# Expert rows turned two slots ahead, their rounding placed behind the turned gelu, and more unread matmuls in attention

### Which function is being tuned?

```python
x = x + 0.5 * ffn(layernorm(x), Wg, bg, W1, b1, W2, b2, gamma, beta)
x = x + attention(layernorm(x), w_q, w_k, w_v, w_o)      # 16 heads of 8, rope
x = x + 0.5 * ffn(layernorm(x), ...)                     # the same weights

def ffn(x, ...):                                         # 8 experts, hidden 512
    logits = x @ Wg + bg
    top2_vals, top2_idx = top_k(logits, 2)
    scores = softmax(top2_vals)
    h = gelu(x @ W1[e] + b1[e])                          # for the two chosen e
    y = h @ W2[e] + b2[e]
    return layer_norm(x + sum(scores * y), gamma, beta)
```

### Which lines change?

Rows are turned two slots ahead instead of one, except around the slot at which the second part of the schedule comes in (`EARLY`); `bx` becomes double-buffered. ScalarE's and VectorE's split of the rows moves behind the split of the turned gelu, and `pick` behind both. The ones for the bias no longer travel in the rows: they are set once in partition 127 of `bx`, the id takes their column, and a sorted row has 128 words instead of 129. In attention two unread matmuls are put ahead of the swapped projection (`qk_swapped`) from batch 1 on, and in batch 1 two ahead of the output projection.

```diff
-ROW = D + 1
+ROW = D
...
+def rows_in(phase, s):
+    early = EARLY[phase]
+    if s == early - 2:
+        return ()
+    rows = (early, early + 1) if s == early - 1 else (s + 2,)
+    return tuple(i for i in rows if i < SLOTS)
...
-        bx = sb("bx", [P, 2, P], F32R)
+        bx = sb("bx", [P, 2, 2, P], F32R)
...
+            gp.memset(bx_hi.bitcast(F32), 1.0).then_inc(consts_set, 1)
+            gp.memset(bx_lo.bitcast(F32), 0.0).then_inc(consts_set, 1)
... (TensorE, expert slots)
                     if s == 0 and phase == 0:
                         pe.wait_ge(w_split, 5)
                         turn_rows(n0)
+                        turn_rows(n0 + 1)
...
+                    if s == 0 and phase == 1:
+                        turn_rows(n0 + 1)
                     if s < SLOTS:
                         up(n0 + s, experts[s])
-                    if s + 1 < SLOTS:
-                        turn_rows(n0 + s + 1)
+                    for i in rows_in(phase, s)[0:1]:
+                        turn_rows(n0 + i)
...
                         turn_g(n0 + s - 1)
                     if s >= 2:
                         down(n0 + s - 2, experts[s - 2])
+                    for i in rows_in(phase, s)[1:2]:
+                        turn_rows(n0 + i)
... (TensorE, attention)
+                elif b == 1:
+                    scores_owned(b + 1, 5)
+                    keep_busy(2 * (5 % MAX_BUF), 2)
...
                 if project_next:
+                    if b:
+                        scores_owned(b + 1, 6)
+                        keep_busy(2 * (6 % MAX_BUF), 2)
                     qk_swapped(b + 2, p)
... (ScalarE)
             def rows_high(n):
                 act.wait_ge(bx_filled, n + 1)
-                if n >= 1:
-                    act.wait_ge(h_filled, n)
-                act.activation(bx_hi, ps[:, X_BANK, 0:P], ACT.Copy).then_inc(bx_hi_done, 1)
+                if n >= 2:
+                    act.wait_ge(h_filled, n - 1)
+                act.activation(bx_hi[0:P - 1, n % 2, :], ps[0:P - 1, X_BANK, 0:P], ACT.Copy).then_inc(bx_hi_done, 1)
...
                     if s < SLOTS:
                         gelu(n0 + s)
-                    if s + 1 < SLOTS:
+                    if s + 1 == EARLY[phase]:
                         rows_high(n0 + s + 1)
-                        pick(n0 + s + 1)
                     if s >= 1:
                         g_high(n0 + s - 1)
+                    for i in rows_in(phase, s)[-1:]:
+                        rows_high(n0 + i)
+                    if s + 1 < SLOTS:
+                        pick(n0 + s + 1)
... (VectorE)
                 for s in range(SLOTS + 2):
-                    if s + 1 < SLOTS:
+                    if s + 1 == EARLY[phase]:
                         rows_low(n0 + s + 1)
                     if 1 <= s <= SLOTS:
                         g_low(n0 + s - 1)
                     if s >= 2:
                         y_out(n0 + s - 2)
+                    for i in rows_in(phase, s)[-1:]:
+                        rows_low(n0 + i)
```

More of the change, by code:

```diff
@@ L53 @@
 FRONT = GT - 1
-CONSTS_SET = 12
+CONSTS_SET = 13
 SCHED_STEPS = (23, 20, 23, 19)
@@ L252, in build @@
         y_end = stage[:, 4096:6144].rearrange("p (b k t d) -> p b k t d", b=BATCH // 2, k=PICKS, t=BT)
-        bx = sb("bx", [P, 2, P], F32R)
-        bx_hi, bx_lo = bx[:, 0, :], bx[:, 1, :]
+        bx = sb("bx", [P, 2, 2, P], F32R)
+        bx_hi, bx_lo = bx[:, 0, :, :], bx[:, 1, :, :]
         bg_hi = ring_hi[:, 2048:3072].rearrange("p (s c n) -> p s c n", s=2, c=CH)
@@ L488, in second_ids @@
                     gp.wait_ge(scattered[(q - 3) % PAIRS], 16 * 4 * ((q - 3) // PAIRS + 1))
-                gp.tensor_copy(rows2[:, q % 3, :, D:D + 1].bitcast(U32),
+                gp.tensor_copy(rows2[:, q % 3, :, D - 1:D].bitcast(U32),
                                ids_sb[:, 1, 2 * r:2 * r + 2].unsqueeze(2)).then_inc(ids_set, 1)
@@ L521, in scatter_y @@
                 gp.indirect_dma_start(
-                    expert_y, bass.IndirectOffsetOnAxis(ap=x_row(n, slice(D, D + 1)).bitcast(U32), axis=0),
+                    expert_y, bass.IndirectOffsetOnAxis(ap=x_row(n, slice(D - 1, D)).bitcast(U32), axis=0),
                     y_rows[:, n % YB, :], None).then_inc(y_scattered[n % YB], 16)
@@ L599, in _ @@
             gp.memset(order[:, 0, 0:EXPERTS], 0.0).then_inc(consts_set, 1)
-            gp.memset(rows1[:, :, D:D + 1], 1.0).then_inc(consts_set, 1)
+            gp.memset(bx_hi.bitcast(F32), 1.0).then_inc(consts_set, 1)
+            gp.memset(bx_lo.bitcast(F32), 0.0).then_inc(consts_set, 1)
             gp.memset(shift.bitcast(F32), 0.0).then_inc(shift_zeroed, 1)
@@ L765, in up @@
                 lo = w1_lo[:, bass.ds(e, 1), :].rearrange("p a n -> p (a n)")
-                pe.matmul(o, bx_hi, hi, start=True, stop=False)
-                pe.matmul(o, bx_hi, lo, start=False, stop=False)
-                pe.matmul(o, bx_lo, hi, start=False, stop=True).then_inc(h_filled, 1)
+                pe.matmul(o, bx_hi[:, n % 2, :], hi, start=True, stop=False)
+                pe.matmul(o, bx_hi[:, n % 2, :], lo, start=False, stop=False)
+                pe.matmul(o, bx_lo[:, n % 2, :], hi, start=False, stop=True).then_inc(h_filled, 1)
             def turn_g(n):
@@ L1194, in second_rows @@
                 act.wait_ge(ids_set, q + 2)
-                act.activation(rows2[:, q % 3, :, 0:D], rows1[:, 2 * r:2 * r + 2, 1:1 + D], ACT.Copy)\
+                act.activation(rows2[:, q % 3, :, 0:D - 1], rows1[:, 2 * r:2 * r + 2, 1:D], ACT.Copy)\
                     .then_inc(rows2_done, 1)
@@ L1260, in blocks @@
                     rows_high(n0)
+                    rows_high(n0 + 1)
                     pick(n0)
+                else:
+                    rows_high(n0 + 1)
                 for s in range(SLOTS + 1):
@@ L1717, in rows_low @@
                 vec.wait_ge(bx_hi_done, n + 1)
-                vec.tensor_tensor(bx_lo, ps[:, X_BANK, 0:P], bx_hi.bitcast(F32), ALU.subtract)\
+                if n >= 2:
+                    vec.wait_ge(h_filled, n - 1)
+                vec.tensor_tensor(bx_lo[0:P - 1, n % 2, :], ps[0:P - 1, X_BANK, 0:P],
+                                  bx_hi[0:P - 1, n % 2, :].bitcast(F32), ALU.subtract)\
                     .then_inc(bx_lo_done, 1)
@@ L1738, in blocks @@
                 rows_low(n0)
+                rows_low(n0 + 1)
                 for s in range(SLOTS + 2):
-                    if s + 1 < SLOTS:
+                    if s + 1 == EARLY[phase]:
                         rows_low(n0 + s + 1)
@@ L2057, in shape_constants @@
     fill = np.zeros((SROWS, ROW), np.uint32)
-    fill[:, D] = PICKS * TOKENS + np.arange(SROWS)
+    fill[:, D - 1] = PICKS * TOKENS + np.arange(SROWS)
     rank_mats = np.zeros((P, P + EXPERTS + P), np.float32)
```

### Where does the old version spend its time?

How to read it: one execution, slowest core, us unless ns; L and a number is a source line. 1 busy time by engine, 2 the same in 40 slices (tenths; PEclk the granted TensorE clock), 3 DMA queues, 4 the chain that set the end, 5 groups by cost and what they waited for, 6 DMA issues and landing times. The chain is left out here.

```text
span 499.4 us, 10269 instructions
## 1 busy us (share of the span) xinstructions
PE 413.7 (83%) x3166; PEld 326.6 (65%) x3166; DVE 354.9 (71%) x1149; ACT 256.9 (51%) x518; POOL 209.7 (42%) x269
## 2 busy tenths in 40 slices
PE   5754769999899997989888889988988799999910
PEld 4432559888789865666575656655577698888800
DVE  5877244655886878999999999784365655568856
ACT  2512325866466553756566565755544456666500
POOL 4564663785545321120323343143046467435531
PEclk9856867999999997999999999998789789999975
DMA  9611721113111018950000000000112112132331
GB/s 283 255 43 31 219 67 43 54 54 97 49 47 37 23 57 291 296 179 22 14 19 2 23 12 13 12 22 22 43 33 59 39 49 59 55 92 70 91 110 43
DMA packets 33203, 37.81 MB, mean 76 GB/s; under 512 B 5504, under 2 KB 28032, under 8 KB 32752
## 3 DMA queue, kind: packets, MB, share of 16 engines
q1 hardware_dynamic: 28144, 27.36, 18.7%
q0 software_dynamic: 4544, 9.35, 5.5%
q10 hardware_dynamic: 464, 0.44, 0.4%
HBM read 26.71 MB, written 20.36 MB: 94 GB/s over the span
## 5 line engine op out<-in xcount | busy, mean ns | idle before, releaser
L1247 ACT ACTIVATE stage<-ps 128x512 f32<-128x512 f32 x78 | 46.6, 598 | 88.1 <-PE ps L768 71.9
L1838 DVE TENSOR_REDUCE mx<-ps 128x4 f32<-128x1024 f32 x64 | 77.2, 1214 | 6.7 <-PE ps L888 6.5
L1724 DVE TENSOR_TENSOR ring_hi<-ps,ring_hi 128x512 fp32r<-128x512 f32 x78 | 53.8, 690 | 36.6 <-ACT ring_hi L1254 30.2
L1302 ACT ACTIVATE stage<-ps 128x1024 f32<-128x1024 f32 x64 | 65.5, 1023 | 27.7 <-PE ps L899 27.0
L793 PE MATMUL ps<-w_hl,ring_hi 128*128 x234 | 68.4, 361 | 10.4 <-DVE stage L1732 7.1
L794 PE MATMUL ps<-w_hl,ring_hi 128*128 x312 | 62.6, 242 | 0.0
L502 POOL DMA_INDIRECT sorted_x<-rows,place_at x32 | 32.0, 1001 | 70.8 <-DVE place_at L1542 54.5
L521 POOL DMA_INDIRECT expert_y<-stage x39 | 38.9, 998 | 50.8 <-DVE stage L1732 49.1
L521 POOL DMA_INDIRECT expert_y<-stage,arena x39 | 38.8, 994 | 47.4 <-DVE stage L1732 42.4
L793 PEld LDWEIGHTS ps<-w_hl,ring_hi 128*128 128x128 f32 x234 | 46.5, 199 | 16.8 <-issue 15.4
L794 PEld LDWEIGHTS ps<-w_hl,ring_hi 128*128 128x128 f32 x312 | 56.9, 201 | 0.0
(11 more groups left out here) (204 smaller groups left out, 1025.0 us busy)
## 6 DMA issues: line engine op xcount, KB each, us to landing
sorted_x<-fill SPq DMA_DIRECT2D x8, 1096.5 KB, 17.3
stage<-w SPq DMA_DIRECT2D x16, 256.0 KB, 6.1
y_got<-expert_y SPq DMA_DIRECT2D x24, 128.0 KB, 2.3
stage<-sorted_x SPq DMA_DIRECT2D x39, 64.5 KB
arena<-sorted_x SPq DMA_DIRECT2D x39, 64.5 KB
x_tok<-x SPq DMA_DIRECT2D x4, 256.0 KB, 5.0
sorted_x<-rows,place_at POOLq DMA_INDIRECT x64
stage<-sel SPq DMA_DIRECT2D x1, 1024.0 KB
```

What stands on the lines that cost most here:

```text
L1247: act.activation(g_full[:, s, :], ps[:, H_BANK, :], ACT.Gelu).then_inc(g_done, 1)
L1302: act.activation(prob[:, 2 * v:2 * v + 2, :], ps[:, at:at + 2, :], ACT.Exp, scale=SCALE)\
L1724: vec.tensor_tensor(bg_lo[:, s, :, :].rearrange("p c n -> p (c n)"), ps[:, g_bank(n), :], bg_hi[:, s, :, :].rearrange("p c n -> p (c n)"). ...
L1838: vec.tensor_reduce(mx[:, t, :].rearrange("p (r g j) -> p r j g", r=2, g=2)[:, pair, 2 * jp:2 * jp + 2, :], ps[:, at:at + 2, :].rearrange( ...
```

### How fast was the old version?

| what | value |
|---|---|
| median time | 504.29 us (504.19 to 504.33) |
| profiled execution | 501.22 us, span 499.4 us |
| TensorE (PE) busy | 413.7 us, 83% |
| VectorE (DVE) busy | 354.9 us, 71% |
| ScalarE (ACT) busy | 256.9 us, 51% |
| PE idle before the up-projection's first pass (L766) | 6.7 us, of it 5.1 behind DVE's bx |
| PE idle before the down-projection (L793) | 10.4 us |
| DVE busy, 240 to 270 us (attention) | 28.77 of 30 us, PE clock 1.00 |

### What was predicted before the run?

The prediction took TensorE to set the pace before the change, and an added wait for the turned rows' single bank after it. Dense slots +14 us, starts -3 to 4, attention 0 to 0.5: about +10, 514.0 us, range 504.5 to 520.0.

### Did it help?

Slower: a run takes 3.9% more time than it did.

The kernel with the change took 521.93 us (median of ten runs, 518.88 to 525.97) against 504.31 us of the kernel before (ten runs, 498.00 to 507.70): slower, a ratio of 1.039 with a 95% interval of 1.033 to 1.045. The profiled execution of the changed kernel took 523.04 us, with a span of 521.2 us; that of the kernel before had a span of 499.4 us, so the two traces lie 21.8 us apart and the medians 17.6 us. Single executions scatter by 7 to 10 us.

A forecast was written before the change was run, and what follows sets the result against it.

The forecast's parts named there:

- The ring itself: Dense expert slots: turning waits for the previous slot's low part, 2.86 us around against 2.53, about 0.3 us more per slot.
- The number of dense slots: Both expert phases: some 48 of the 78 slots are dense enough to pay the added wait, 14 us more.
- the credit at the starts: Slow slots at both phase starts: may give back 3 to 4 us, as their up-projections need no fresh rows.
- Attention: Ahead of the swapped projection: two unread matmuls fill existing waits at an already full clock, 0 to 0.5 us.
- Little to remove: Expert blocks under way: TensorE, busy 9.99 of 10 us at full clock, sets the pace, leaving little for earlier rows.

### Why the direction of the prediction was right and its time was not

**The main cause** is a wait that the change closed into a ring. One PSUM bank holds the turned rows, and the next turning waits until VectorE has taken their low part; the change put that low part behind the low part of the turned gelu and the output sum, which themselves follow from TensorE's work behind the last turning. A dense slot rose from 2.49 to 2.79 us, and TensorE now waited 0.3 us in it at the turning. The changed kernel took 521.93 us against 504.31, a ratio of 1.039. With a second bank taken in turn with the first, over 43 of the 78 slots, and nothing else altered, the ratio to the kernel before was 1.001 (509.77 us); with one bank and only the roundings put back ahead, 1.000 (0.996 to 1.004, 507.61 us). In the same series of runs the changed kernel with nothing but one load moved took 524.57 us, so opening the ring gave back 15 to 17 us, and in the traces 15 us of it lie in the 36 dense slots (99.4 us with the ring; 84.3 with the second bank, 84.7 with the roundings ahead; 90.2 in the kernel before). The two cures have nothing in common but that each opens the ring, and both keep the shorter rows, the split over 127 partitions and the later `pick`, which are thereby ruled out as the cause of the loss in the dense slots. The Trainium skill, page "PSUM — Partial Sum Buffer", section "PSUM bank collisions raise a hardware error", asks for a semaphore per bank (or bank and quadrant) and not per address; so the second buffer was put into another bank. What a collision does, no run here shows.

**The ring itself.** The prediction had it as the main term and summed it to 2.86 us; it took 2.79 us in slot after slot (19 waits of 6.6 us in all from 90 to 150 us). The forecast of 0.3 us more per slot was right: slots 13 to 23 of phase 0 rose by 3.0 us over ten slots, and slots 17 to 29 of phase 1 by 3.9 us over twelve.

**The number of dense slots was mis-sized.** The prediction took 48 slots and 14 us; the rows it names give the length of a dense slot, not how many there are. The 36 slots from 9 to 23 of phase 0 and from 13 to 35 of phase 1 lost 9.2 us, and slots 23 to 38 of phase 0 only 0.2 us: there all but two slots were already 2.9 to 3.7 us long before, with other work between them, so a ring of 2.79 us was not the longest path. This term was 5 us too large, and that it hid part of the misses below was luck.

**The step that failed is the credit at the starts.** The prediction let the slow slots at the start of a phase give back 3 to 4 us, since their up-projections need no fresh rows. They gave nothing back: they cost 3.3 us in phase 0 and 4.4 us in phase 1. How much of that is scatter can be judged from two more traces, one of the kernel before with only its attention altered, one of the changed kernel with one late load moved. Phase 0 took 35.5 and 37.5 us with the old slots, 38.8 and 37.2 us with the new, which is not clear of the scatter; phase 1 took 47.8 and 49.3 us with the old, 52.2 and 53.3 us with the new, which is.

In phase 1 the waits for bx moved from the up-projection to the turning of a later slot, where TensorE has other work queued behind it. It stood there for 1.7 us, because the low part of the rows waited for their high part, and ScalarE had that behind a table load of 1.28 us; VectorE itself was idle for 2.6 us. The kernel before has the same load at the same place, and its only wait for bx there was 0.6 us. With the roundings put back ahead this wait is still 1.7 us: turning two ahead into one bank is enough for it. From 369.3 to 377 us, behind the wait, the granted clock was 0.50, the 1.2 GHz level, where the kernel before ran its first slots, from 360 to 370 us, at 1.00, 2.4 GHz; it had its own low stretches around them, and over slots 0 to 13 of the phase the means are 0.81 with the change and 0.86 before, so the clock is a part of that loss only. The Trainium skill, page "TensorE: Matmul & The Clock Gate", section "Part 1: The HAM clock gate (the "warmup" mystery)", says that the default state is the throttled one and that activity releases it; the trace agrees in that the clock fell behind TensorE's idle time and came back with its work. How the phase-1 loss splits between the wait, the clock and the order was not isolated.

In phase 0 the longest wait of TensorE, 8.2 us, ended with the rows' low part too, but VectorE had idled 8.6 us for ScalarE's high part of a turned gelu, and ScalarE 8.1 us for something that the trace does not name. That wait of ScalarE was 4.0 and 4.1 us in the two traces with the old slots and 5.9 to 8.1 us in the four with the new; its cause stays open. The 2.7 us to the first gelu were not isolated either: with the old slots that stretch took 53.5 and 54.7 us, with the new ones 55.1 to 57.2 us, and in the trace of the changed kernel TensorE also waits 0.8 us there for the rows of slot 1.

**A term was missing.** Turning two slots ahead asks for rows two slots ahead. Those of slot 37 in phase 1 are loaded behind a wait for a combined batch, and TensorE, which works in order, held everything else for 2.1 us until they landed; for 3.7 us from then on the clock was 0.54. The time from one gelu to the next was 6.2 us there, where the kernel before had 2.5 us, and the last three slots together lost 3.0 us. With that one load issued earlier they took 7.8 us, the 7.7 us of the kernel before.

**Attention** was taken as 0 to 0.5 us, and with its unread matmuls alone the kernel stood at a ratio of 1.002 (0.997 to 1.007): no effect that can be told from the scatter, though they filled 6 us of TensorE's waits.

**"Little to remove" was wrong too.** The prediction read a TensorE busy for 9.99 of 10 us as one that sets the pace. With the second bank and the rest of the change kept, slots 13 to 23 took 2.31 us, 0.18 us less than before: without the ring the change carries a gain in the dense slots, and the ring spent it. Which part gives that gain (rows two ahead, the double-buffered `bx`, `pick` behind, shorter rows) was not separated.

**The medians together:** 17.6 us slower where about 10 us were forecast, because the credit at the starts had the wrong sign and the stall at slot 37 and the 2.7 us to the first gelu were not in the sum; the dense slots, taken 5 us too high, covered part of it.

### What carries over to other kernels?

Before work is moved behind something else, follow the buffer that it frees: write down who waits for that buffer, and whether the work now ahead of it descends from that same waiter; if so, add the durations around the ring and compare them with the present period. Prefetching one stage deeper needs a buffer at every place that the data pass, here the PSUM bank as well as `bx`, and a source that is loaded one stage earlier too, or an in-order engine holds everything behind the missing piece. And in such a loop an order that looks better for one engine is to be checked at the stretches with extra work on the others.

### What did the runs show of the hardware that was not expected?

A TensorE shown busy all the time can still have slack. Windows of 20 us of dense slots, of the kernel before and then of the one with the roundings put back ahead:

```profile
90.00:110.00 20.00, 19.99 (x141) 17.68 (x140) 11.87 (x29) 14.93 (x37) 17.01 (x15) 1.00 0.20 54
```

```profile
92.00:112.00 20.00, 20.00 (x147) 18.19 (x146) 12.80 (x30) 15.70 (x39) 17.17 (x16) 1.00 0.18 55
```

Both show it busy throughout at full clock, yet the second did 147 instructions where the first did 141. The ends of matmuls are modelled and overlap the next start, so small gaps do not appear as idle; the count of instructions in a window tells more than the busy share.

A short stall costs more than its length: with 2.1 us of waiting at the turning of slot 37 one gelu followed the last after 6.2 us, 3.4 us more than the 2.79 us with that load issued earlier. The wait grew by 1.8 us (from 0.3); the rest fits the 3.7 us behind it at a granted clock of 0.54, which at full clock would take about 2.0 us by an estimate from these two numbers.
